# Out projection, norm and residual of three time quarters inside the recurrence, and routing by time quarters

**Profiler page.** One profiled execution on the slowest core, in us unless ns is written; L12 is line 12 of the kernel. 1 busy time (PEld: TensorE's weight loads), 2 busy tenths in 40 slices (PEclk: granted clock), 3 DMA queues, 4 the chain that ended last, 5 costly groups with the idle time before them and its releaser, 6 DMA issues. The chain is left out here.

```text
span 841.8 us, 9127 instructions
## 1 busy us (share of the span) xinstructions
PE 580.8 (69%) x2715; PEld 404.5 (48%) x2715; DVE 513.5 (61%) x1358; ACT 273.5 (32%) x480; POOL 564.4 (67%) x561
## 2 busy tenths in 40 slices
PE   2537999992274678768787776666844529999960
PEld 2424777772142335444554444433634416777750
DVE  5663433250959688888879797766378673423334
ACT  1113323330265545364536453210221213233310
POOL 1777777764459969889798989800005777777673
PEclk9999999997596889999999999865875559999985
DMA  9913544823104040404032231400030133445617
GB/s 313 399 49 105 162 131 149 256 66 107 26 0 114 0 112 1 113 6 107 25 87 62 51 86 29 112 0 0 1 100 26 50 99 118 143 146 162 203 42 203
DMA packets 79122, 83.36 MB, mean 99 GB/s; under 512 B 7541, under 2 KB 67620, under 8 KB 76001
## 3 DMA queue, kind: packets, MB, share of 16 engines
q1 hardware_dynamic: 70880, 66.49, 28.1%
q0 software_dynamic: 8192, 16.29, 5.7%
HBM read 53.90 MB, written 29.36 MB: 99 GB/s over the span
## 5 line engine op out<-in xcount | busy, mean ns | idle before, releaser
L873 PE MATMUL att_ps_u<-att_Y_S,constants 128*128 128x256 f32 x256 | 100.3, 477 | 77.5 <-DVE att_Y_S L1350 77.3
L873 PEld LDWEIGHTS att_ps_u<-att_Y_S,constants 128*128 128x128 f32 x256 | 43.6, 212 | 145.5 <-DVE att_Y_S L1350 143.1
L293 POOL DMA_INDIRECT dispatched_rows<-second_normalised,second_slot x64 | 69.2, 1082 | 57.9 <-DVE second_slot L535 39.6
L293 POOL DMA_INDIRECT dispatched_rows<-first_normalised,first_slot x64 | 67.2, 1050 | 39.9 <-DVE first_slot L535 22.0
L1366 DVE TENSOR_TENSOR att_Y_S<-att_ps_u,att_K_bar 128x256 f32<-128x256 f32 x128 | 54.2, 423 | 59.9 <-PE att_ps_u L873 59.9
L302 POOL DMA_INDIRECT expert_outputs<-first_y,first_put_rows x64 | 70.0, 1094 | 22.8 <-issue 18.6
L302 POOL DMA_INDIRECT expert_outputs<-second_y,second_put_rows x64 | 68.9, 1076 | 24.0 <-issue 18.3
L873 PE MATMUL att_ps_o<-att_Z_S,constants 128*128 128x256 f32 x256 | 80.7, 417 | 0.0
L1368 DVE TENSOR_REDUCE att_ps_states<-att_Y_S 128x64 f32<-128x320 f32 x128 | 63.4, 495 | 4.4
L1350 DVE TENSOR_TENSOR att_Y_S<-att_Y_and_decay,att_ps_states 128x320 f32<-128x320 f32 x128 | 62.3, 486 | 5.0
L480 ACT ACTIVATE first_hT<-first_bank 128x512 f32<-128x512 f32 x64 | 37.9, 597 | 78.8 <-PE first_bank L404 78.8
(11 more groups left out here) (297 smaller groups left out, 1219.1 us busy)
## 6 DMA issues: line engine op xcount, KB each, us to landing
att_X_spread<-spread_columns SPq DMA_DIRECT2D x16, 1024.0 KB, 6.9
first_w<-in_L_ffn_w SPq DMA_DIRECT2D x32, 256.0 KB, 3.5
second_w<-in_L_ffn_w SPq DMA_DIRECT2D x32, 256.0 KB, 3.4
dispatched_rows<-first_expert_rows SPq DMA_DIRECT2D x4, 1024.0 KB, 9.1
expert_outputs<-first_expert_rows SPq DMA_DIRECT2D x4, 1024.0 KB, 16.4
first_expert_rows<-dispatched_rows SPq DMA_DIRECT2D x16, 256.0 KB, 4.1
second_expert_rows<-dispatched_rows SPq DMA_DIRECT2D x16, 256.0 KB, 4.5
second_normalised<-expert_outputs SPq DMA_DIRECT2D x8, 512.0 KB, 6.7
```

The lines of the kernel that those rows point to most:

```text
L293: nc.gpsimd.indirect_dma_start(out=g.xe_dram, out_offset=bass.IndirectOffsetOnAxis(ap=R.slot[:, k, t:t + 1], axis=0), in_=xn[:, t, :], in_ ...
L873: return nc.tensor.matmul(out, w, x, start=start, stop=stop, skip_group_check=not (start and stop))
```

**Timings so far.**

| | before |
|---|---|
| median of 3 | 847.59 us (842.35 to 848.59) |
| profiled execution, its own time | 843.66 us |
| its span | 841.8 us |
| PE / DVE / ACT / POOL busy | 580.8 / 513.5 / 273.5 / 564.4 us |
| DMA, mean over the span | 99 GB/s |
| mean granted TensorE clock | 0.869 |

**Task.**

```python
x = x + 0.5 * ffn(layernorm(x), router_w, w1, w2, bias)
x = x + attn(layernorm(x), ...)
x = x + 0.5 * ffn(layernorm(x), router_w, w1, w2, bias)

def attn(x):                      # b=8, n=512, d=128, H=16, HD=8
    ...
    def step(S, inp):
        qt, kt, vt, at, gkt = inp
        S = S * jnp.exp(gkt)[..., None]
        sab = jnp.einsum('bhk,bhkv->bhv', at, S)
        S = S + kt[..., None] * (sab[..., None, :] + vt[..., None, :])
        return S, jnp.einsum('bhk,bhkv->bhv', qt, S)
    o = scan(step) * sigmoid(x @ Wog1 @ Wog2)
    mu = o.mean(-1, keepdims=True)
    var = ((o - mu) ** 2).mean(-1, keepdims=True)
    return (o - mu) * rsqrt(var + 1e-05) * norm_w @ Wo

def ffn(x):                       # 8 experts, top 2, hidden 512, 512 slots for each expert and rank
    scores = softmax(x @ router_w)
    weights, experts = top_k(scores, 2)
    out = 0
    for k in range(2):            # the first 512 tokens of each expert, in token order
        out += dispatch_compute(x, experts[:, k], w1, w2, 512) * weights[:, k]
    return out + bias
```

**Change tried.** Statistics and projection of time quarters 0 to 2 are done inside blocks 6 and 7: TensorE projects two tiles at a time (`project_out`), VectorE takes the statistics, ScalarE keeps the projection, and GpSimd scales it and adds it to x. The last quarter is done at the start of the second expert step, out of PSUM. That step takes its tiles by time quarter and normalises quarters 0 and 2 on ScalarE, 1 on GpSimd and 3 on VectorE; the first choices of all tiles are placed at once, and the first dispatch follows. In attention itself, quarters 1 to 3 are normalised on ScalarE instead of VectorE, the last in block 0. At its head GpSimd's two residual additions wait until VectorE has made its own, three of the four row loads are issued in the attention stage, and the drain of GpSimd at the end of the first expert step is left out. The semaphores of dispatch and scatter are shared by both expert steps and count on. The stage `attention_output` is gone.

```diff
+def load_last_rows(g, sp, q):
+
+    sp.dma_start(by_time(g.projected, q), g.y_dram[T:2 * T, :].rearrange("(b q p) d -> p q b d", q=4, p=P)[:, q]
+                 ).then_inc(g.last_rows[q], 16)
 
 ...
+            if attended:
+                pool.wait_ge(offsets_ready, 1)
+                for b in range(NB):
+                    n, t = NB + b, 4 * b + 1
+                    ins = nc.gpsimd.tensor_scalar(xn[:, t, :], g.x[:, t, :], g.x_scale[:, 0, n:n + 1], g.x_scale[:, 6, n:n + 1],
+                                                  ALU.subtract, ALU.mult)
+                ins.then_inc(rows_last[0], 1)
+                pool.wait_ge(rows_last[0], 1)
+                pool.wait_ge(rows_ready, 2)
+                pool.wait_ge(rows_last[1], 1)
+                pool.wait_ge(R.slots_known[0], 1)
+                for t in range(NTILE):
+                    dispatch(0, t)
+            for q in range(0 if attended else 4):
 ...
+            def project_last(m):
+
+                for j in range(2):
+                    ins = nc.tensor.matmul(last_bank[m][:, j, :], g.oT[:, 2 * m + j, 3 * P:4 * P], g.W.out, start=True, stop=True)
+                ins.then_inc(projected, 1)
 ...
+            if attended:
+                for m in range(4):
+                    project_last(m)
 ...
+            def normalise(q):
+
+                act.wait_ge(offsets_ready, 1)
+                for b in range(NB):
+                    n, t = NB * q + b, 4 * b + q
+                    ins = nc.scalar.activation(xn[:, t, :], g.x[:, t, :], ACT.Identity, bias=g.x_scale[:, 7, n:n + 1],
+                                               scale=g.x_scale[:, 6, n:n + 1])
+                ins.then_inc(rows_ready, 1)
 ...
+            if attended:
+                normalise(0)
+                root_of_last(1, g.out_scale)
+                for n in range(4):
+                    columns(n)
+                normalise(2)
+                root_of_last(2, g.x_scale)
+                for n in range(4, NG):
+                    columns(n)
 ...
+            def offsets_of_earlier():
+
+                s = slice(0, 3 * NB)
+                scale_of_variance(nc, dve, norm, g.x_scale[:, :, s], g.x_root, 1)
+                V.scalar_tensor_tensor(g.x_scale[:, 7, s], g.x_scale[:, 0, s], -1.0, g.x_scale[:, 6, s], ALU.mult, ALU.mult
+                                       ).then_inc(offsets_ready, 1)
+
+            def attend_last():
+
+                for m in range(4):
+                    dve.wait_ge(projected, m + 1)
+                    for j in range(2):
+                        ins = V.bn_stats(g.out_stats[:, 3 * NB + 2 * m + j, :], last_bank[m][:, j, D:2 * D])
+                ins.then_inc(measured, 1)
+                dve.wait_ge(measured, 1)
+                variance_of_stats(nc, dve, norm, g.out_stats[:, last, :], g.out_scale[:, :, last], var_ready)
+                scale_of_variance(nc, dve, norm, g.out_scale[:, :, last], root_ready, 1)
+                for b in range(NB):
+                    t, n = 4 * b + 3, 3 * NB + b
+                    ins = V.scalar_tensor_tensor(g.x[:, t, :], last_bank[b // 2][:, b % 2, 0:D], g.out_scale[:, 6, n:n + 1],
+                                                 g.x[:, t, :], ALU.mult, ALU.add)
+                ins.then_inc(summed_in, 1)
+                dve.wait_ge(summed_in, 1)
+                for b in range(NB):
+                    ins = V.bn_stats(g.stats[:, 3 * NB + b, :], g.x[:, 4 * b + 3, :])
+                ins.then_inc(measured, 1)
+                dve.wait_ge(measured, 2)
+                variance_of_stats(nc, dve, norm, g.stats[:, last, :], g.x_scale[:, :, last], var_ready)
+
+            def normalise_last():
+                scale_of_variance(nc, dve, norm, g.x_scale[:, :, last], root_ready, 2)
+                for b in range(NB):
+                    n, t = 3 * NB + b, 4 * b + 3
+                    ins = V.tensor_scalar(xn[:, t, :], g.x[:, t, :], g.x_scale[:, 0, n:n + 1], g.x_scale[:, 6, n:n + 1],
+                                          ALU.subtract, ALU.mult)
+                ins.then_inc(rows_last[1], 1)
 ...
+            def choose_by_time(lo, hi):
+
+                n = hi - lo
+
+                def some(a):
+                    return a.rearrange("p (b q) e -> p b q e", q=4)[:, :, lo:hi, :]
+
+                def column(a):
+                    return a.rearrange("p (b q) -> p b q", q=4)[:, :, lo:hi]
+
+                def spread(a):
+                    return column(a).rearrange("p b (q o) -> p b q o", o=1).broadcast_to([P, NB, n, E])
+                ties = g.c("tieorder").rearrange("p (b q e) -> p b q e", b=1, q=1).broadcast_to([P, NB, n, E])
+                d, w = some(R.shifted[:, :, :]), some(R.work[:, :, :])
+                scores = some(logits_last if lo == 3 else logits)
+                dve.wait_ge(scored, 2 * hi)
+                route(V.tensor_reduce(column(R.rowmax[:, 0, :]), scores, AX, ALU.max))
+                V.tensor_tensor(d, scores, spread(R.rowmax[:, 0, :]), ALU.subtract).then_inc(R.shift_known, 1)
+                dve.wait_ge(R.shift_known, 1 if lo == 0 else 2)
+                route(V.tensor_scalar(w, d, 0.0, None, ALU.is_equal))
+                route(V.tensor_tensor(w, w, ties, ALU.mult))
+                route(V.tensor_reduce(column(R.order[:, 0, :]), w, AX, ALU.max))
+                dst = first_all.rearrange("p e (b q) -> p b q e", q=4)[:, :, lo:hi, :]
+                route(V.tensor_tensor(dst, w, spread(R.order[:, 0, :]), ALU.is_equal))
+
+            def running_first():
+                V.tensor_tensor_scan(first_all_sum.rearrange("p e t -> p (e t)"), g.c("segment"),
+                                     first_all.rearrange("p e t -> p (e t)"), 0.0, ALU.mult, ALU.add).then_inc(R.chosen[0], 1)
+
 ...
+            if attended:
+                offsets_of_earlier()
+                attend_last()
+                normalise_last()
+                choose_by_time(0, 3)
+                choose_by_time(3, 4)
+                running_first()
+                place_all(0)
+            else:
 ...
+            for q in range(1, 4):
+                load_last_rows(g, sp, q)
 ...
+        fill_bank = [p1[0]] * 8 + [p1[0], p1[1]] * 2
 ...
+        def fills_at(i, c):
+            if i == NBK - 2:
+                return c // 2 if c >= 0 and c % 2 == 0 else None
+            return 7 + c if i == NBK - 1 and 1 <= c <= 4 else None
 ...
+            def project_out(n):
+                q, m = n // 4, n % 4
+                if n == 0:
+                    pe.wait_ge(k_made, NBK)
+                elif n == 9:
+                    pe.wait_ge(act2, act2_count(NBK - 1, "og"))
+                else:
+                    pe.wait_ge(proj_kept, n if n < 10 else n - 1)
+                pe.wait_ge(o_ready, 2 * q + 2)
+                for j in range(2):
+                    ins = nc.tensor.matmul(fill(n)[:, j, :], g.oT[:, 2 * m + j, P * q:P * (q + 1)], W.out, start=True, stop=True)
+                ins.then_inc(projected, 1)
 
 ...
+                    if fills_at(i, c) is not None:
+                        project_out(fills_at(i, c))
 ...
+            def normalise(q):
+
+                act.wait_ge(scaled, 1 if q == 1 else 2)
+                if q >= 2:
+                    act.wait_ge(turned, 2 * q - 2)
+                for b in range(NB):
+                    n = NB * q + b
+                    ins = nc.scalar.activation(nrows[:, q % 2, b, :], g.x[:, 4 * b + q, :], ACT.Identity,
+                                               bias=stat_work[:, 7, n:n + 1], scale=stat_work[:, 6, n:n + 1])
+                ins.then_inc(rows_ready, 1)
 ...
+            def keep_projection(n):
+                q, m = n // 4, n % 4
+                act.wait_ge(o_measured, n + 1)
+                nc.scalar.activation(xnT[:, 2 * m:2 * m + 2, P * q:P * (q + 1)], fill(n)[:, :, 0:D], ACT.Copy).then_inc(proj_kept, 1)
 ...
-                            for n in ((2, 3) if i == -2 else range(4, 8)):
-                                columns(n)
+                            normalise(i + 3)
+                            columns(2 * i + 6)
+                            columns(2 * i + 7)
+                        if c == 8 and i == 0:
+                            normalise(3)
+                        if c == 10 and i == 0:
+                            columns(6)
+                        if c == 12 and i == 0:
+                            columns(7)
 ...
+            def add_attention(q):
+
+                pool.wait_ge(o_scaled, 1 if q < 2 else 2)
+                pool.wait_ge(proj_kept, 4 * q + 4)
+                rows = xnT[:, :, P * q:P * (q + 1)]
+                w = g.out_scale[:, 6, NB * q:NB * (q + 1)].rearrange("p (b o) -> p b o", o=1).broadcast_to([P, NB, D])
+                G.tensor_tensor(rows, rows, w, ALU.mult).then_inc(proj_scaled, 1)
+                pool.wait_ge(proj_scaled, q + 1)
+                G.tensor_tensor(by_time(g.x, q), by_time(g.x, q), rows, ALU.add).then_inc(x_added, 1)
 ...
             pool.wait_ge(zero, 1)
```

(111 more changed lines are left out.)

231 lines of the change are left out of this document (110 added, 121 removed).

**Estimate beforehand.** The prediction took the head of attention and the stretch from last state to second dispatch as the waits in question, with GpSimd pacing the dispatches: 847.6 - 9 - 12.3 = 826, less 1 for bubbles, 825 us, range 815 to 834.

**After the run.** The kernel now needs 2.5% less time.

The changed kernel takes 823.64 us (median of 4, 822.51 to 824.81) against 845.38 us before (median of 4, 842.35 to 848.59): a ratio of 0.9745, 95% interval 0.9711 to 0.978. The profiled execution took 822.61 us, its span is 820.8 us. The two traces show where the 21.0 us of span went.

A forecast was written before the change was run, and what follows sets the result against it.

The forecast's parts named there:

- Head: Head of attention: GpSimd's wait, later row loads, one drain dropped and 24 normalisations on ScalarE save together about 9 us.
- The 7.6 us for the eight adds: Head of attention: making GpSimd wait until VectorE has added both its quarters takes some 7.6 us out.
- 1 to 2 us were forecast to come back: Head of attention: GpSimd's 8.7 us of work then lies beside VectorE's statistics, costing 1 to 2 us.
- The 24 normalisations on ScalarE: Head of attention: moving them, with three later row loads and one drain dropped, gives roughly another 3 us.
- Blocks 6 and 7: Recurrence: inserted statistics mostly fit VectorE's gaps, a few scalings stall, extra matmuls may keep the clock up; zero net.
- a few steps of 0.5 us: Blocks 6 and 7: extra matmuls may keep the clock up a few steps longer, 0.5 us each.
- The stalls that were named: Blocks 6 and 7: GpSimd's three wide multiply-adds beside VectorE will stall a few scalings, inside the zero net.
- the tail: After the recurrence: 601.9 + 6 + 17.5 + 1.5 = 626.9, so the first dispatch starts 12.3 us earlier.
- The dispatches themselves: Second dispatch: 32 issues paced by GpSimd stay the path; three bubbles from feeding by quarter vanish, 1 us.
- The slower case: Block 7: stalls of about 1.5 us in 16 steps, head gain lost, dispatches idling: 852 us; slower by over 1%: 0.02.

**Why the prediction was right.**

The time of 823.64 us lies 1.4 us from the 825 us forecast. The mechanisms were mostly the ones named, but only some of the terms had the right size, and that the sum came so close is partly luck. The forecast gains added up to 22.3 us, taken off 847.6 us, while the kernel before measured 845.38 us. The traces show 21.0 us: 8.0 of the head are left when block 6 opens, 2.1 come in blocks 6 and 7, 0.8 in the earlier start of the next stage, 7.9 from there to the first dispatch, 1.9 in the dispatches and 0.3 behind them. (A block is 64 time positions of the recurrence in 16 steps; block 7 is the last.)

What caused the gain. Its main cause is the shorter stretch behind the recurrence, 10.9 of the 21.0 us; the head of attention gives 8.0 and blocks 6 and 7 give 2.1.

The head of attention: with GpSimd's additions after VectorE's, no drain and three row loads issued later, and nothing else changed, the kernel takes 838.18 instead of 845.67 us: 7.5 us by the medians, 5 to 14 us by the interval of the ratio.

The stretch behind the recurrence: projection and statistics took 19.9 us for 32 tiles before the residual could start; for the last quarter alone they take 7.2 us. Routing all tiles before the first dispatch gives 4.8 us of that back (22.2 instead of 17.5 us from residual to dispatch). With the head edits and, in blocks 6 and 7, matmuls whose result nobody reads in place of the moved projections, but no work moved, the kernel takes 830.04 us; the whole change is 6.4 us below that by the medians, 5 by the ratios to the kernel before. From the last step to the first dispatch the changed kernel takes 39.3 us and that one 49.5 us, and it pays 4.7 of those 10.2 us for the work in blocks 6 and 7.

The clock: the unread matmuls alone shorten blocks 6 and 7 from 81.6 to 74.1 us, at a granted clock of 1.00 and 0.79 instead of 0.87 and 0.54. In the changed kernel the moved projections are matmuls at the same places and the clock is 1.00 and 0.74, but the two blocks still take 79.5 us, since the work added on the other engines lengthens steps.

Point by point:

- Head, forecast about 9 us, measured 8.5 at block 1. The 7.6 us for the eight adds that took 9.75 us beside GpSimd are in the trace (2.19 us now). But the wait is not what removes them: with the wait taken out again those adds still took 2.19 us, since VectorE's rows now land first, 4.4 us before GpSimd's. What the wait is worth is 3.5 us of the time: without it GpSimd stalls the small operations of the first quarter's scales, with it those of the second quarter's (5.9 us in three operations, where 1 to 2 us were forecast to come back). The earlier start of the adds, 3.7 us, came with the drain left out and the loads moved; the two were not tried apart.
- The 24 normalisations on ScalarE, forecast as part of a further 3 us: worth nothing to the recurrence. With them back on VectorE, where 16 of them took 16.73 us, block 1 opened 1.7 us earlier than in the changed kernel, and the time of 826.15 us (821.02 to 827.95) can't be told from it. Between the normalised first quarter and block 1 the lead of 11.3 us shrank to 8.5. GpSimd's first product of block 1 leads by only 6.7 us (270.25 instead of 276.93), and TensorE waited 3.75 us for one of the products that follow it.
- Blocks 6 and 7, forecast zero net, measured 2.1 us shorter. Both halves of this term were too small: a few steps of 0.5 us were taken for the clock, and it is worth 7.5 us when nothing else is added; the added work took 5.4 us of that back. The stalls that were named did come: one operation of 8 elements took 1.87 us beside GpSimd's wide multiply, its step took 4.17 us, and TensorE idled 3.04 us. The clock fell in the next step. That the idle time dropped it is not shown: with the unread matmuls it fell without a stall, two steps later, so the stall can have cost two or three steps at half clock at most, 1.2 us.
- The step that failed is the tail: the first dispatch was forecast 12.3 us earlier relative to the start of the stage behind attention, and came 7.9 us earlier (29.4 instead of 37.4 us), 8.7 with the stage's own earlier start. The terms that were too small: projection and statistics of the last quarter took 7.2 us, not 6; from its residual to the first dispatch it took 22.2 us, not 19. VectorE had the quarter normalised at 607.35, TensorE reached it at 609.28, behind the scores of quarter 2, which took 3.58 us for 16 matmuls; quarter 0's had taken 1.95 us at full clock. Giving half of the quarter that GpSimd normalises (6.2 us) to ScalarE did not help: the dispatch came 0.9 us later, at 825.15 us in all. By the rows the chain there is the relay of transposes, copies and scores on TensorE and ScalarE; no run raised the clock there to test it.
- The dispatches themselves, forecast 1 us, gave 1.9: 32 issues in 42.5 instead of 44.4 us. The expert loop behind them moved with them, unchanged (152.7 us after, 153.0 before).

The slower case, stalls in every step of block 7 at 852 us, did not come: GpSimd's six wide operations held VectorE's small ones in two neighbouring steps, one of them badly (0.54 and 1.87 us, then 0.67 us). Its price was not added up either: 16 stalls of 1.5 us without the head's gain and with the 12.3 us of the tail come to about 859 us.

Two rules of the Trainium skill bear on these rows. The Trainium skill's page "GPSIMD Engine Reference", section "Specifications", says that GpSimd contends with VectorE instructions that run in a two-port mode or have two SBUF inputs. The traces agree: a tensor_tensor of two SBUF inputs on 8 elements took 1.87 us beside GpSimd, while bn_stats with one input took its usual 0.2 us a tile, and the recurrence's product of an SBUF and a PSUM operand its usual 0.49 us.

The Trainium skill's page "TensorE: Matmul & The Clock Gate", section "What's actually happening", says that the throttled state is the default and that activity releases it. The traces agree: extra matmuls raised the granted clock of block 7 from 0.54 to 0.79.

**What to carry to other kernels.**

Work that fills idle steps of TensorE can be worth more than its own time if the chain at that place runs at half clock: price the clock from a step at each level (here 2.27 and 2.79 us) and count the steps. Before moving small VectorE operations into a latency chain, look at what GpSimd runs at that moment, since each can wait for the end of a whole wide GpSimd instruction. A slow stretch next to the critical path, even one of 16 us, need not cost anything: look for the next thing that was waiting too. And check a sum that comes out right term by term: here the largest term was 4.4 us too large.

**What the runs showed of the hardware.**

A VectorE operation of 0.16 to 0.18 us took 1.84 to 2.31 us when it ran beside a GpSimd instruction of 1.9 to 2.35 us over nearly its whole length: it ended with GpSimd's instruction. bn_stats (eight tiles in 1.65 us beside GpSimd, 1.64 without) and operations with a PSUM operand (0.49 us) were not held.

TensorE fell to half clock although it was at work for much of the time: in block 7 of the kernel before it was busy 28.4 of 41.1 us at a mean clock of 0.54. An edit far away goes with a shift of such phases: with the head edits alone block 6 ran at 0.69 instead of 0.87 and took 44.0 instead of 40.5 us, without any edit in it, in the one execution profiled of each.

Eight normalisations of a 128x128 tile took 2.14 us on VectorE, 3.18 us on ScalarE, and 6.22 us on GpSimd.
